# Two decoder layers with mixtures of experts, fp32, one batch row per core: the first up weights move from SyncE's DMA queue to ScalarE's

## The diff under test

The issue of `w_first` leaves SyncE's program, where it stood between the first part of the pack and the first pair, and goes into ScalarE's, between ScalarE's part of the pack and `b2`. Its source, its target, its size and its semaphore stay. SyncE gives out pair 0 right behind its part of the pack.

```diff
             sp.dma_start(packed[:, X_T:CTX_T], pack[:, X_T:CTX_T]).then_inc(first_in, 16)
-            sp.dma_start(up_of(0).rearrange("p k f -> p (k f)"), w_first).then_inc(first_up_in, 16)
             for v in range(FIRST1):
                 load_pair(v)
...
             act.dma_start(packed[:, CTX_T:GATE1], pack[:, CTX_T:GATE1]).then_inc(second_in, 16)
+            act.dma_start(up_of(0).rearrange("p k f -> p (k f)"), w_first).then_inc(first_up_in, 16)
             act.dma_start(b2_sb[:], b2).then_inc(b2_in, 16)
             nc.scalar.preload_act_table(ACT.Exp)
             act.wait_ge(second_in, 16)
```

## What the kernel has to compute

```python
x = x + tanh(g_xattn[0]) * xattn0(layernorm(x), ctx, mask)     # softmax attention over 128 tokens
x = x + tanh(g_ffn[0])   * moe0(layernorm(x))                   # E=8 experts, F=1024, top 2, gelu
x = x + tanh(g_xattn[1]) * xattn1(layernorm(x), ctx, ctx)       # sigmoid scores
x = x + tanh(g_ffn[1])   * moe1(layernorm(x))                   # E=64, I=176, top 6, silu, + a shared expert
# moe0: h = gelu(einsum('nd,edf->enf', x, w1) + b1); out = einsum('ne,end->nd', comb, einsum('enf,efd->end', h, w2) + b2)
```

## The kernel as it stood

| what | value |
|---|---|
| time, median of 3 runs | 149.19 us (149.17 to 149.3) |
| profiled execution, its own time | 149.9 us |
| span of the slowest core in it | 148.0 us (cores 147.4 to 148.0) |
| granted TensorE clock | 0.999 to 1.000 on all cores |
| PE busy | 142.1 us (96%) |
| DVE, ACT busy | 110.9 us (75%), 92.0 us (62%) |
| DMA | 41.74 MB, mean 282 GB/s |
| chain that ended last | PE 67%, DMA 24%, DVE 4% |
| ScalarE's first table load | at 1.90 us, 1.28 us long |
| `ctx_s`, the first use of ScalarE's part of the pack | at 3.85 us, after 0.67 us of waiting for it |

### Its profile

One profiled execution on the slowest core, in us unless ns is written; L12 is line 12 of the kernel. 1 busy time (PEld: TensorE's weight loads), 2 busy tenths in 40 slices (PEclk: granted clock), 3 DMA queues, 4 the chain that ended last, 5 costly groups with the idle time before them and its releaser, 6 DMA issues.

```text
span 148.0 us, 2907 instructions; the slowest of 8 cores (147.4 to 148.0 us)
## 1 busy us (share of the span) xinstructions
PE 142.1 (96%) x1099; PEld 135.2 (91%) x1099; DVE 110.9 (75%) x194; ACT 92.0 (62%) x172; POOL 4.9 (3%) x14
## 2 busy tenths in 40 slices
PE   7989999999999999969999999999999999999992
PEld 7969999989999999857999999999999999999991
DVE  0547999878778788683689987698777776777762
ACT  3157966555768555827669976767766557666330
POOL 2101400000000000000100000000000000000000
PEclk9999999999999999999999999999999999999999
DMA  5999999999999999999999999999999999700001
GB/s 126 224 303 339 317 319 352 339 326 299 352 326 326 339 337 303 353 332 339 310 352 341 319 359 328 345 310 343 339 345 330 330 352 324 261 6 0 0 4 35
DMA packets 6509, 41.74 MB, mean 282 GB/s; under 512 B 728, under 2 KB 1248, under 8 KB 1760
## 3 DMA queue, kind: packets, MB, share of 16 engines
q1 hardware_dynamic: 6336, 41.36, 85.1%
q10 hardware_dynamic: 160, 0.20, 0.4%
HBM read 41.42 MB, written 0.13 MB: 281 GB/s over the span
## 4 chain that ended last, share of the span: by engine, by line
PE 67%; DMA 24%; DVE 4%; issue 2%; ACT 1%; POOL 0%; DVEq 0%; POOLq 0%
PE ps_up L297 33%; DMA weights_sb<-in_w_pairs 24%; PE ps_o L336 14%; PE ps_o L338 7%; PE ps_up L265 3%; PE ps_up L311 2%; PE ps_o L325 2%; PE ps_o L326 1%; PE ps_o L327 1%; PE ps_m L359 1%; ACT split L472 1%; PE ps_up L441 1%; PE ps_a L373 1%; DVE stats L587 1%; PE ps_up L431 0%
## 5 line engine op out<-in xcount | busy, mean ns | idle before, releaser
L297 PE MATMUL ps_up<-xt,weights_sb 128*128 128x128 f32 x592 | 71.9, 275 | 0.0
L297 PEld LDWEIGHTS ps_up<-xt,weights_sb 128*128 128x128 f32 x592 | 69.0, 192 | 0.9
L593 DVE TENSOR_TENSOR split<-weights_sb,split 128x1024 fp32r<-128x1024 f32 x38 | 46.3, 1220 | 5.4 <-ACT split L472 5.4
L472 ACT ACTIVATE split<-weights_sb 128x1024 fp32r<-128x1024 f32 x38 | 40.1, 1059 | 9.0 <-DMA weights_sb<-in_w_pairs 9.0
L336 PE MATMUL ps_o<-split,hid_hi 128*128 128x512 f32 x84 | 31.8, 413 | 0.0
L603 DVE TENSOR_TENSOR hid_lo<-hid,hid_hi 128x512 fp32r<-128x512 f32 (+1 forms) x38 | 26.0, 684 | 1.6 <-ACT hid_hi L482 1.0
L505 ACT ACTIVATE act_sb<-ps_up 128x512 f32<-128x512 f32 x21 | 12.5, 597 | 17.6 <-PE ps_up L297 17.6
L338 PE MATMUL ps_o<-split,hid_lo 128*128 128x256 f32 x84 | 23.4, 279 | 0.0
L664 DVE TENSOR_TENSOR hid<-act_sb,comb_t 128x512 f32<-128x512 f32 x21 | 14.5, 691 | 10.7 <-ACT act_sb L505 10.7
L325 PE MATMUL ps_o<-split,hid_hi 128*128 128x256 f32 x68 | 20.4, 301 | 0.7 <-DVE hid_lo L603 0.7
L494 ACT ACTIVATE hid<-ps_up,packed 128x128 f32<-128x128 f32 x60 | 17.0, 369 | 6.5 <-PE ps_up L297 6.5
(11 more groups left out here) (146 smaller groups left out, 83.7 us busy)
## 6 DMA issues: line engine op xcount, KB each, us to landing
weights_sb<-in_w_pairs SPq DMA_DIRECT2D x37, 1024.0 KB, 27.6
sh_up_sb<-in_w_sh_up SPq DMA_DIRECT2D x1, 768.0 KB, 31.3
weights_sb<-in_w_first SPq DMA_DIRECT2D x1, 512.0 KB, 5.8
weights_sb<-in_w_last SPq DMA_DIRECT2D x1, 512.0 KB, 24.3
sh_down_sb<-in_w_sh_down SPq DMA_DIRECT2D x1, 384.0 KB, 31.7
packed<-in_pack ACTq DMA_DIRECT2D x1, 190.0 KB, 3.1
packed<-in_pack SPq DMA_DIRECT2D x1, 128.0 KB, 2.8
out_x<-x_rows SPq DMA_DIRECT2D x1, 128.0 KB, 1.8
```

The lines of the kernel that those rows point to most:

```text
L297: m = nc.tensor.matmul(dst[:, c * S:(c + 1) * S], up_of(v)[:, k, c * P:(c + 1) * P], (xr_t if v == 0 else xt)[:, k, :], start=k == 0, stop ...
L472: nc.scalar.activation(split[:, v % SPLIT_SLOTS, 0, :], down_of(v), ACT.Copy).then_inc(w_hi, 1)
L593: nc.vector.tensor_tensor(split[:, slot, 1, :], down_of(v), split[:, slot, 0, :].bitcast(F32), ALU.subtract).then_inc(w_lo, 1)
```

## Timing with the edit

Run time went up by 1.3%.

| what | before | after |
|---|---|---|
| time, median of 6 | 149.20 us (149.03 to 149.34) | 151.22 us (150.53 to 153.77) |
| ratio | | 1.0133, 95% interval 1.0103 to 1.0163 |
| profiled execution | 149.9 us | 150.53 us |
| span of its slowest core | 148.0 us (cores 147.4 to 148.0) | 148.6 us (cores 147.0 to 148.6) |

The change makes the kernel slower by 1.3%, and its executions spread over far more than before. Executions of more than 1.5% above the fastest of the same kernel are left out of every ratio; here that is the one of 153.77 us, and the five others have a median of 150.91 us.

What follows compares the result with a forecast made beforehand. TensorE's nearly gapless work from 10.46 us was taken as the bound, with the first layer's end hanging on the pair stream. 149.19 - 0.1 (earlier pairs) + 0.0 = 149.1 us, range 148.7 to 149.7.

Steps and rivals of the forecast that it cites:

- How the queues share the engines: At the start, SyncE's and ScalarE's queues advance packet by packet, 8 KB pair rows against 4 KB first up weight rows.
- The landing at 9.2 us: First up weights and pair 0 are in once about 1.85 MB have moved, at 9.2 us instead of 7.0.
- the margin: First up weights land 1.3 us ahead of their use by TensorE; before the change, 3.5 us ahead.
- One core for eight: A single landing time, 9.2 us, was given for the first up weights, with no spread over cores.
- A late start absorbed up to 0.7 us: TensorE's 0.71 us idle at the first layer's end absorbs a late first product up to about 0.7 us.
- An earlier pair stream, 0.1 us: Pair 0 issued 0.41 us sooner fills idle DMA time at the ramp: 0.3 us at most, 0.1 counted.
- ScalarE's extra issue, which was to delay its table load inside a wait: Table load pushed some 0.4 us into a 0.67 us wait for the pack, without reaching the chain.
- The strongest way to slower that the prediction named: Pairs starve ScalarE's queue; weights near 12 us, TensorE 1.5 us late, 0.7 absorbed: 150.0 us; slower by over 0.2%: 0.20.

Runs made afterwards that it cites:

- the filled change: The change plus 4 products of zeros on TensorE ahead of its first up product, against the kernel before: 150.65 us against 149.07, ratio 1.0098.

## Looking back

### Why the prediction was wrong

The prediction was 149.1 us, no change, in a range of 148.7 to 149.7; measured were 151.2 us, with a ratio of 1.013. The main cause of the slowdown: the first up weights (512 KB) now share the 16 DMA engines with the pairs of 1 MB on SyncE's queue, land 9.4 to 10.9 us after their issue on the eight cores instead of 5.5 to 6.6, and TensorE starts its first up product late, on the slowest core at 12.17 us instead of about 10.46. With the change kept and the pairs held back until they were in, they landed in 4.7 to 5.6 us and no core waited for them. With the queues untouched and TensorE alone kept idle until about 12.0 us (11.29 to 12.16 us on the eight cores), the kernel took 151.2 to 151.9 us, as slow as with the change or slower; each of those executions also had one to three cores whose granted clock fell after the idle time.

Point by point:

- **How the queues share the engines: right.** The prediction had them advance packet by packet, 4 KB rows against 8 KB. The trace after has 49 packets of SyncE's queue beside 48 of ScalarE's in 6 to 8 us, with 0.40 and 0.20 MB. The Trainium skill's page "DMA: Bandwidth & Descriptors", section "Queues, rings and completion order", has each engine take turns between its queue rows by packets; the counts of 49 and 48 agree.
- **The landing at 9.2 us: wrong, and the first step that failed.** The sum took the moment at which the bytes of the pack, the first up weights and pair 0 had moved, on average over the engines, as the landing. It also put these bytes at 1.85 MB; 1,854 KB are 1.90 MB in the units of the windows, which makes it 9.4 us. In the trace after, that average was nearly right: by 10.0 us ScalarE's queue had moved 0.70 MB, the 0.19 MB of its part of the pack and practically all of the first up weights. But they landed at 12.12 us on core 4, with only 17 packets (0.03 MB) of that queue in the last 2.2 us. On the eight cores the landing was at about 10.6 to 12.1 us. The trace of before held the warning: there the weights landed at 7.0 us, when the windows give 0.47 + 0.83 x 3.3 / 3.7 = 1.21 MB moved, with only 0.85 MB queued up to their end. Those 0.36 MB more, at 303 GB/s, are 1.2 us; added, they turn 9.4 into 10.6 us and the margin into none. On the same page, in the section "Why a DMA increments its semaphore by 16 and not by 1", the Trainium skill says that only the full 16 means that all data has landed; the 2.1 us between the bytes and the landing agree with that.
- **One core for eight: wrong.** The landing was worked out for one core, and the slowest of eight counts. In the traced execution of the change the starts are 10.62 to 12.17 us, and the spans 147.0 to 148.6 us; the core at 10.62 us is no slower than the kernel before.
- **A late start absorbed up to 0.7 us: wrong for the time.** The prediction took 0.71 us in which TensorE waits at the end of the first layer, for a split whose pair came late, as slack. That wait belonged to the one profiled execution (149.9 us, spans of 147.4 to 148.0 us). In it the step even holds: core 7 starts its first up product at 11.25 us, 0.8 us after most others, has no such wait, and its span of 147.8 us is no longer than theirs. But in 17 other executions of the kernel before, timed beside the experiments, the slowest span is 147.0 to 147.8 us, mostly 147.0 to 147.4. In the traces of the change and of the kernels that only start TensorE late, the span is the start plus 136.2 to 136.5 us where the clock holds, on all cores but one (136.7): 12.01 and 148.4, 12.17 and 148.6, 13.36 and 149.7. The same sum puts a start at 10.46 at 146.9 us, which is where the kernel before mostly lies. So nothing of the delay is given back. No trace of such a usual execution of before was taken; that it has no such wait is argued from its spans, and from the weight stream: by 30 us the profiled execution had moved 8.58 MB in the mean of its cores, and the two kernels that have the same queues and only start TensorE late had moved 8.76 and 8.75 MB.
- **The clock: not in the prediction.** While TensorE waits idle, its granted clock sometimes falls from 2.4 to 1.2 GHz. When the change was timed a second time, core 7 waited 0.90 us, ran at 0.50 in 12 to 14 us, and needed 148.9 us, 1.4 more than another core with about the same start (11.15 us, 147.5 us). A mean clock of 0.986 to 0.989 marks such a core: 8 of the 72 core spans in nine executions of the change, in five of the nine. (A tenth, of 153.77 us, is not counted; two of its cores had 0.986 and 0.977, and whether that is the same fall stays open.) Those five have a median of 150.99 us, the other four 150.53 (149.5, 150.53, 150.53, 151.54). With 1.4 us taken off each fallen core, the slowest core of those five would be shorter by 0.9 to 1.4 us. From both, an estimate: of a loss of some 1.8 us the late landing alone makes 1.1 to 1.3 us and the falls 0.5 to 0.7 us on average; the split rests on nine executions and is not shown more closely. With four products of zeros ahead of the first up product, no clock fell in six executions, but the time was 150.65 us, 1.0098 (1.006 to 1.0137) of the kernel before: the late landing on the slowest core remains. The Trainium skill's page "TensorE: Matmul & The Clock Gate", section "What's actually happening", has the gate follow how busy TensorE has been recently, with these two levels; the fall after the idle wait agrees, though other cores kept their clock through a wait as long.
- **An earlier pair stream, 0.1 us: not seen.** By 11.1 us the cores had moved 2.49 and 2.46 MB in the mean in the two traces of the change, and 2.46 and 2.49 MB in the traces of the two kernels with the queues of before and a late TensorE. The profiled execution of before had 2.35 MB, but it was a slow one. Nor could a small gain show in the time, as TensorE waits for no pair in the traces of the change. A core of the change that started at 10.45 us has 146.9 us, within the 146.3 to 147.4 us of most core spans of the kernel before.
- **ScalarE's extra issue, which was to delay its table load inside a wait: right.** The table load starts at 2.27 us instead of 1.90 and still ends at 3.55, before the pack is used at 3.58.
- **The strongest way to slower that the prediction named** was the right event, weights at about 12 us and a start 1.5 us late (on the slowest core 1.7), by another way and at the wrong price. ScalarE's queue was not starved: it kept its turn packet by packet, and its last packets came late. The price of 150.0 us had 0.7 us absorbed; without that it is 150.7 us, and the estimated 0.5 to 0.7 us of the falls bring it to 151.2 or more, near the measured time.

### What to carry to other kernels

A transfer that the first heavy product waits for is best given out ahead of the big stream, on the stream's own queue: so it landed 5.5 to 6.6 us after its issue here, with the first pair given out right behind it. On a second queue beside a stream with rows of twice its size, two bytes of the stream moved for each of its own, and it took 9.4 to 10.9 us. Holding the stream back until it has landed is no cure: that kernel took 153.3 us. When a landing is estimated from bytes moved, take the lag from a landing that the trace has, and add the spread over the cores, as the slowest one counts. A wait seen in one profiled execution should be counted as slack only if that execution's time is close to the median; here it was 149.9 us against 149.2.

### What was not expected of the hardware

- A transfer of 512 KB beside a busy queue had moved nearly all its bytes by 10.0 us and landed at 12.12; its landing varied from 9.4 to 10.9 us after issue between cores of one execution, for the same code.
- The length of the idle time alone does not say whether the clock falls. With 1.55 us of it one core of the change kept 2.4 GHz, with 0.90 us another fell; with an equal wait of 1.39 us, in the kernel where TensorE alone waits, core 6 fell and core 0 did not. What decides it stays open. No fall was seen in 32 core spans with the time filled by products of zeros, nor in 48 of the filled change, which had waits of up to 0.90 us left behind the filler.
